# One more batch on a merged projection matrix, and a new order of calls, in a fused conditional projection and gated feed-forward kernel

**Trace summary.** The page is one execution under the profiler, slowest core; times in us unless marked ns, Lnnn a source line. Parts: engine busy times, 40 slices in busy tenths (PEclk is TensorE's granted clock), DMA queues, the critical chain, the costliest instruction groups (busy, mean ns, idle before and its releaser), DMA issues.

```text
span 204.6 us, 2518 instructions
## 1 busy us (share of the span) xinstructions
PE 198.9 (97%) x888; PEld 162.8 (80%) x888; DVE 158.7 (78%) x172; ACT 116.4 (57%) x154; POOL 64.4 (31%) x64
## 2 busy tenths in 40 slices
PE   7899999999999999999999999999999999999994
PEld 5488889888888888888878886888887888888882
DVE  0637799999997725858498699689899978979631
ACT  4570639998787767364756543558357376436000
POOL 2225330004002092845949899620600000000000
PEclk9999999999999999999999999999999999999999
DMA  6899978256341397303223002200000000011232
GB/s 203 304 406 404 404 279 303 84 187 205 103 154 51 116 388 267 104 0 118 91 103 95 9 10 95 106 0 0 2 0 0 3 0 0 0 54 51 103 128 77
DMA packets 8940, 25.59 MB, mean 125 GB/s; under 512 B 1120, under 2 KB 1376, under 8 KB 8800
## 3 DMA queue, kind: packets, MB, share of 16 engines
q1 hardware_dynamic: 8496, 24.78, 33.4%
q10 hardware_dynamic: 432, 0.66, 1.0%
HBM read 23.33 MB, written 2.10 MB: 124 GB/s over the span
## 4 chain that ended last, share of the span: by engine, by line
PE 88%; DVE 4%; DMA 3%; issue 1%; ACT 1%; SPq 1%; DVEq 0%; ACTq 0%
PE q L1134 72%; DMA w<-w_dram 3%; PE q L1149 2%; PE q L1162 2%; PE q L1163 2%; PE q L1143 2%; PE q L1146 2%; DVE w_lo L857 2%; PE q L1192 2%; DVE act L882 2%; PE q L1176 1%; PE q L1177 1%; PE q L1181 1%; SPq L202 0%; DVEq L25 0%
## 5 line engine op out<-in xcount | busy, mean ns | idle before, releaser
L1134 PE MATMUL q<-ft_hi,w_hi 128*128 128x512 f32 x110 | 34.0, 391 | 0.5 <-ACT q L512 0.5
L1134 PE MATMUL q<-ft_lo,w_hi 128*128 128x512 f32 x110 | 33.9, 389 | 0.0
L1134 PE MATMUL q<-ft_hi,w_lo 128*128 128x512 f32 x110 | 33.9, 389 | 0.0
L1134 PEld LDWEIGHTS q<-ft_hi,w_hi 128*128 128x128 f32 x110 | 20.5, 188 | 5.4 <-issue 0.9
L1134 PEld LDWEIGHTS q<-ft_hi,w_lo 128*128 128x128 f32 x110 | 20.6, 188 | 4.3
L857 DVE TENSOR_TENSOR w_lo<-s_raw,w_hi 128x1280 fp32r<-128x1280 f32 x11 | 19.9, 1809 | 5.4 <-ACT w_hi L521 5.4
L1134 PEld LDWEIGHTS q<-ft_lo,w_hi 128*128 128x128 f32 x110 | 20.6, 188 | 4.3
L338 POOL TENSOR_TENSOR s_raw<-s_raw 128x256 f32<-128x256 f32 x11 | 10.4, 946 | 33.7 <-DMA s_raw<-gate_up_dram 33.7
L521 ACT CAST w_hi<-s_raw 128x1280 fp32r<-128x1280 f32 x11 | 14.0, 1269 | 10.1 <-PE q L1134 8.6
L1134 PE MATMUL q<-af_lo,df_hi 128*128 128x512 f32 x70 | 19.5, 390 | 0.0
L1134 PE MATMUL q<-af_hi,df_hi 128*128 128x512 f32 x70 | 19.4, 389 | 0.0
(11 more groups left out here) (119 smaller groups left out, 405.4 us busy)
## 6 DMA issues: line engine op xcount, KB each, us to landing
mask<-mask_dram SPq DMA_DIRECT2D x16, 512.0 KB, 8.1
s_raw<-gate_up_dram SPq DMA_DIRECT2D x11, 512.0 KB, 3.2
g_raw<-gate_up_dram SPq DMA_DIRECT2D x11, 256.0 KB, 5.2
d_raw<-down_dram SPq DMA_DIRECT2D x1, 2816.0 KB, 10.8
xT<-xT_dram SPq DMA_DIRECT2D x8, 256.0 KB, 7.2
yT_dram<-y SPq DMA_DIRECT2D x7, 256.0 KB, 2.0
w<-w_dram ACTq DMA_DIRECT2D x2, 256.0 KB, 4.2
w<-w_dram SPq DMA_DIRECT2D x2, 256.0 KB, 5.9
```

The costliest lines, as they stand in the source:

```text
L1134: return nc.tensor.matmul(out, stationary, moving, start=start, stop=True, skip_group_check=True)
```

**Starting point.**

- median of 3 runs: 206.7 us
- profiled execution: its time, its span: 206.37 us, 204.6 us
- TensorE busy: 198.9 us (97%), 888 matmuls
- VectorE busy: 158.7 us (78%)
- ScalarE busy: 116.4 us (57%)
- GpSimd busy: 64.4 us (31%)
- granted TensorE clock: 1.0 throughout
- DMA: 25.59 MB, mean 125 GB/s

**Reference program.**

```python
h = einsum('bsi,oi->bso', x, W) + b
h = h + einsum('bsi,bio->bso', x, 2*mask - 1) * coeff[:, None, None]
y = (silu(h @ W_gate.T) * (h @ W_up.T)) @ W_down.T
out = x + y          # x: 8 x 128 x 512, mask: 8 x 512 x 512 of int32, W_gate, W_up: 1376 x 512
```

**Patch.** Batch 4 joins M_TYPE and LESS_C, so it is computed as batches 5 to 7 are. All five engines get a new order of calls: coeff is loaded first, x of batch 1 behind the weights, bias ahead of mask 0, and mask 4 ahead of masks 2 and 3; ScalarE and VectorE split x of batch 0, then the weights, then x of batch 1. The up and down stages are reordered too, with the same calls.

```diff
-M_TYPE = (5, 6, 7)
-LESS_C = (5, 6, 7)
+M_TYPE = (4, 5, 6, 7)
+LESS_C = (4, 5, 6, 7)
...
@@ SyncE: loads
+            load_coeff()
             load_x(0)
-            load_x(1)
             load_w(2)
             load_w(3)
-            load_coeff()
+            load_x(1)
+            load_bias()
             load_mask(0)
-            load_bias()
+            load_mask(1)
             load_x(2)
+            load_gate(0)
             load_x(3)
-            load_gate(0)
-            load_mask(1)
+            load_mask(4)
             load_mask(2)
+            load_mask(3)
+            load_gate(1)
             load_x(4)
-            load_gate(1)
-            load_mask(3)
             load_x(5)
-            load_mask(4)
...
@@ GpSimd
             make_sign(0, 1)
+            make_sign(1, 1)
             gate_lo(0)
-            make_sign(1, 1)
             make_sign(2, 1)
             make_sign(3, 1)
             gate_lo(1)
-            make_sign(4, 1)
...
@@ ScalarE
             split_x(0)
-            split_x(1)
             split_w(0)
             split_w(1)
             split_w(2)
             split_w(3)
+            split_x(1)
+            less_c(4, 0)
+            less_c(4, 1)
+            split_x(2)
+            gate_hi(0)
+            split_x(3)
+            m_high(4, 0)
+            split_hT(0)
             less_c(5, 0)
-            less_c(5, 1)
-            split_x(2)
-            split_x(3)
-            gate_hi(0)
-            split_hT(0)
-            split_x(4)
+            m_high(4, 1)
             split_hT(1)
             gate_hi(1)
+            split_x(4)
+            less_c(5, 1)
...
@@ VectorE
             split_x(0)
-            split_x(1)
             split_w(0)
             split_w(1)
+            split_w(3)
+            split_x(1)
             scale_coeff()
-            split_w(3)
             make_sign(0, 0)
+            make_sign(1, 0)
+            add_bias(0)
+            add_bias(1)
             split_x(2)
-            add_bias(0)
-            make_sign(1, 0)
             add_sign(0)
-            add_bias(1)
+            add_sign(1)
+            split_x(3)
+            make_m(4, 0)
+            make_m(4, 1)
             make_sign(2, 0)
-            split_x(3)
+            m_low(4, 0)
             add_bias(2)
-            add_sign(1)
-            split_x(4)
+            make_sign(3, 0)
+            m_low(4, 1)
             split_hT(0)
-            make_sign(3, 0)
             split_hT(1)
             add_sign(2)
             add_bias(3)
-            split_x(5)
-            make_sign(4, 0)
+            split_x(4)
             add_sign(3)
...
@@ TensorE
             project_sign(0)
-            project_w(2)
             project_sign(1)
             transpose_h(0)
+            transpose_h(1)
+            project_w(2)
             project_w(3)
-            transpose_h(1)
             project_sign(2)
             project_sign(3)
+            p1_early(0)
             transpose_h(2)
-            project_w(4)
+            p1_early(1)
             transpose_h(3)
-            project_sign(4)
-            p1_early(0)
-            p1_early(1)
+            project(4)
             p1_late(0)
             p1_late(1)
             p1(2)
             p2(0)
+            p2(1)
             transpose_h(4)
             project(5)
-            p2(1)
             project(6)
...
```

More of the change, by code:

```diff
@@ L243, in store_part @@
                 sp.dma_start(y_d[:, 1, 1, cols], y[7][:, cols]).then_inc(s_stored, 16)
+            load_coeff()
             load_x(0)
-            load_x(1)
             load_w(2)
             load_w(3)
-            load_coeff()
+            load_x(1)
+            load_bias()
             load_mask(0)
-            load_bias()
+            load_mask(1)
             load_x(2)
+            load_gate(0)
             load_x(3)
-            load_gate(0)
-            load_mask(1)
+            load_mask(4)
             load_mask(2)
+            load_mask(3)
+            load_gate(1)
             load_x(4)
-            load_gate(1)
-            load_mask(3)
             load_x(5)
-            load_mask(4)
             load_gate(2)
             load_mask(5)
+            load_x(7)
+            load_x(6)
+            load_gate(3)
+            load_gate(4)
             load_mask(6)
-            load_gate(3)
-            load_x(6)
-            load_gate(4)
             load_mask(7)
@@ L271, in _ @@
             load_gate(6)
-            load_x(7)
             load_gate(7)
@@ L381, in _ @@
             gate_lo(1)
-            make_sign(4, 1)
-            s3(0)
             s1(0)
@@ L386, in _ @@
             s1(1)
+            s3(0)
             s4(0)
@@ L389, in _ @@
             s2(1)
+            s3(1)
             s4(1)
-            s3(1)
+            s2(2)
             s3(2)
-            s2(2)
             s4(2)
+            s3(3)
             s1(3)
             s2(3)
+            s1(4)
             s4(3)
-            s3(3)
-            s1(4)
+            s3(4)
             s2(4)
-            s3(4)
             s4(4)
             s1(5)
+            s2(5)
             s3(5)
-            s2(5)
+            s1(6)
             s4(5)
             s3(6)
-            s1(6)
             s2(6)
@@ L411, in _ @@
             s1(7)
-            s3(7)
             s2(7)
             ds(0)
+            s4(7)
+            s3(7)
             s1(8)
-            s4(7)
+            s3(8)
             s2(8)
-            s3(8)
             s4(8)
+            s1(9)
+            s2(9)
+            s3(9)
+            s4(9)
             ds(1)
[L421 to L424, removed]
+            s3(10)
             s1(10)
-            s4(9)
-            s3(10)
             s2(10)
             s4(10)
+            ds(2)
             ds(3)
@@ L609, in _ @@
             split_w(3)
-            less_c(5, 0)
-            less_c(5, 1)
-            split_x(2)
-            split_x(3)
-            gate_hi(0)
-            split_hT(0)
-            split_x(4)
+            split_x(1)
[6 more added lines that the diff above has]
+            split_hT(0)
+            less_c(5, 0)
+            m_high(4, 1)
             split_hT(1)
             gate_hi(1)
+            split_x(4)
+            less_c(5, 1)
+            gate_hi(2)
             split_x(5)
             split_hT(2)
-            gate_hi(2)
             split_hT(3)
@@ L624, in _ @@
             less_c(6, 0)
+            keep_p1(0)
+            keep_p1(1)
+            split_x(6)
+            m_high(5, 1)
             less_c(6, 1)
-            keep_p1(0)
+            keep_p1(2)
             m_high(6, 0)
-            m_high(5, 1)
-            keep_p1(1)
             gate_hi(3)
-            split_x(6)
+            m_high(6, 1)
+            gate_hi(4)
             take_hT(4)
-            keep_p1(2)
-            m_high(6, 1)
+            split_x(7)
+            less_c(7, 0)
             silu_a(0)
-            less_c(7, 0)
-            gate_hi(4)
-            less_c(7, 1)
             t_high(4)
-            m_high(7, 0)
-            keep_p1(3)
             silu_a(1)
             gate_hi(5)
-            m_high(7, 1)
+            less_c(7, 1)
+            keep_p1(3)
+            take_hT(5)
+            silu_a(2)
             keep_p1(4)
-            split_x(7)
-            silu_a(2)
+            keep_p1(5)
+            m_high(7, 0)
             gate_hi(6)
-            keep_p1(5)
-            take_hT(5)
+            t_high(5)
             silu_a(3)
             gate_hi(7)
-            t_high(5)
             keep_p1(6)
+            m_high(7, 1)
+            take_hT(6)
+            gate_hi(8)
+            keep_p1(7)
+            gate_hi(9)
             silu_a(4)
-            take_hT(6)
-            keep_p1(7)
-            gate_hi(8)
+            t_high(6)
             silu_a(5)
-            gate_hi(9)
-            t_high(6)
+            keep_p1(8)
+            silu_a(6)
+            take_hT(7)
+            gate_hi(10)
             weights_hi(0)
[L663 to L666, removed]
             keep_p1(9)
             t_high(7)
+            keep_p1(10)
             silu_a(7)
             seed(0)
-            keep_p1(10)
             silu_a(8)
@@ L674, in _ @@
             silu_a(9)
-            weights_hi(1)
-            take_u4(0)
             silu_a(10)
             seed(1)
+            take_u4(0)
+            weights_hi(1)
             weights_hi(2)
@@ L682, in _ @@
             seed(2)
+            take_u4(1)
             af0_hi(0)
-            take_u4(1)
+            dform_hi(0)
+            gate_b(1)
             take_u2(2)
             weights_hi(3)
-            gate_b(1)
             take_u4(2)
@@ L691, in _ @@
             take_u2(3)
-            af0_hi(1)
-            take_u4(3)
             gate_b(2)
             seed(4)
+            take_u4(3)
+            take_u2(4)
+            gate_b(3)
             weights_hi(5)
-            take_u2(4)
-            dform_hi(0)
-            gate_b(3)
+            af0_hi(1)
             take_u4(4)
@@ L708, in _ @@
             af0_hi(2)
-            gate_b(5)
             weights_hi(7)
```

(159 more changed lines are left out.)

**Effect.** Change in run time: +1.8%.

The changed kernel takes 210.13 us (median of 4 runs, 209.82 to 210.82) against 206.67 us: ratio 1.018, 95% interval 1.0164 to 1.0195. It is 3.5 us slower, outside the range of the prediction and on its other side.

A forecast was written before the change was run, and what follows sets the result against it. TensorE was taken to bound the kernel nearly everywhere. 206.7 - 1.9 (eight products gone) + 0.4 (start) + 0.1 (added work that doesn't fit idle time) = 205.3 us, range 204.3 to 206.6.

The forecast's parts named there:

- eight products of 0.23 us go from it: Batch 4's products with its sign matrix, 30.38 to 32.31 us, leave TensorE, nothing added there: minus 1.9 us off the end.
- if mask 4 lands early enough: Condition for most of VectorE's added 3.6 us to fit into its 5.5 us idle between 6.79 and 23.07 us.
- The start: First products: project_w(0) gains about 0.5 us, waits for x of batch 1 and mask 1 cost 0.9 us; net plus 0.4.
- The work added on VectorE and ScalarE: Batch 4's merged-matrix work, about 3.6 us net on VectorE, mostly fits early idle time; 0.1 us allowed for the rest.
- The later reordering: The new order of calls in the later stages, taken as neutral, with no term in the sum.
- The strongest way to the other side: Mask 4, x of batch 4 late; VectorE's 3.6 us fall where 94% busy, TensorE waits 2 us more: 207.4 us; slower 0.09.

**Why the prediction was wrong.**

The forecast was 205.3 us, 1.4 us faster; measured were 210.13 us, 3.5 us slower (ratio 1.018, interval 1.0164 to 1.0195).

**The main cause.** The load of mask 4 was put ahead of masks 2 and 3, into the buffer of mask 1, and it waits until mask 1 has been used. The one load queue issues in the order of its list, so it stood still from 10.2 to 16.3 us, the transfers fell to 232 GB/s between 16.3 and 22.5 us, and masks 2 and 3 came late for TensorE. With a buffer of its own for mask 4, and nothing else changed, the kernel took 207.09 us instead of 210.13 us: 3.0 us less, of the 4.3 us that this buffer and the old order of the first loads and splits gave back together. In the kernel before, mask 4 waits for the same buffer with masks 2 and 3 ahead of it, and is issued at 17.26 us; with its new place in the list it is issued at 16.27 us. So mask 4 gained 1.0 us, and mask 2, issued by 8.6 us before, was issued from 18.3 us on. The Trainium skill (DMA: Bandwidth & Descriptors, Rules for kernel authors) advises to issue a transfer early and to wait on its semaphore late, so that its fixed cost is overlapped. No run here shows that fixed cost by itself; what the trace shows is that the earlier place in the list made the issue of mask 4 hardly earlier, since a wait of 6.1 us stood ahead of it, and that this wait delayed loads that did not need the buffer.

**The prediction's steps, one by one.**

- TensorE is the bound, and eight products of 0.23 us go from it: right as to the work, 880 matmuls instead of 888. That the 1.9 us come off the end is not shown. With a buffer of its own for mask 4 and the old start, and batch 4 still on its merged matrix, the kernel took 205.87 us, 0.8 us less than before; but the first product common to both kernels behind batch 4 (p1_late(0)) starts only 0.07 us earlier there than before (33.67 us instead of 33.74 us), so the gain comes behind it, and up to it nearly all of the 1.9 us is lost again.
- Mask 4, of which the prediction says that the added work fits "if mask 4 lands early enough": this is the step that failed, with the largest single loss. The wait of its load for the buffer of mask 1, and the loads that stand behind it in the queue, have no term in the sum; they were put at nothing without a reason. With a buffer of its own for mask 4 the time fell by 3.0 us. That masks 1 and 4 share a buffer stands in the program, and the trace of before shows SyncE waiting for it too, with masks 2 and 3 already issued.
- The start, taken as 0.5 us won and 0.9 us lost, net 0.4 us: a term that was sized too small. The first product started at 6.84 us instead of 6.79 us, so nothing was won: ScalarE could split x of batch 0 only at 5.56 us (4.33 us before, 4.38 us with the old order of the first loads and splits), and so made the high parts of W no earlier. x of batch 1 kept the second weight product waiting until 11.22 us and, by its low part, the one after it until 11.94 us (10.41 and 10.64 us before). With x of batch 1, coeff and bias loaded, and x and W split, in their old order the kernel took 208.45 us, 1.7 us less than the changed kernel; with the buffer for mask 4 in, the same edit was worth 1.2 us (207.09 to 205.87 us). Of the 6.0 us lost up to p1_late(0), 3.0 us go with the buffer (37.93 to 34.92 us), 1.2 us with the old start on top of it (to 33.67 us), and about 1.9 us are there with both. So some 3 us fall on this term, where 0.4 us were forecast.
- The work added on VectorE and ScalarE, taken as 0.1 us: nothing contradicts it. From 32.31 to 66.30 us TensorE idles no more than before, though VectorE is busy for 32.78 us instead of 31.87 us.
- The later reordering as neutral: behind p1_late(0) the changed kernel won 0.7 us, half a microsecond of it a wait of TensorE that is gone.
- The strongest way to the other side was named as mask 4 and x of batch 4 coming too late for VectorE's idle time, with TensorE waiting later, in the stretch where VectorE is busiest. Mask 4 did come late: VectorE idled 3.07 us for its second half. But TensorE did not wait in that later stretch. The loss lay ahead of it, in masks 2 and 3, which the load of mask 4 had held up.

**What adds up.** Alone, the buffer gives back 3.0 us and the old start 1.7 us; together they give 4.3 us. Against the kernel with both, the changed kernel is 4.3 us slower; that kernel is 0.8 us faster than before; 4.3 - 0.8 = 3.5 us, the measured loss. What stays open is the 1.9 us by which the sign product of batch 2 is still late with both edits (24.98 us instead of 23.07 us). 0.4 us of it is there at the sign product of batch 0; the other 1.5 us come up where TensorE waits for sign matrix 1 and for the h of the first transposes, which the new order of products puts right behind one another. No run separated these.

**What to carry to other kernels.**

Before a load is moved forward in a queue, read what its buffer waits for at the new place: the wait holds every load behind it. In the kernel before, the same wait for mask 1's buffer cost nothing that the trace shows: SyncE issued nothing from 13.5 to 17.3 us, but the transfers already issued went on at 401 to 418 GB/s from 12 to 20 us. In the changed kernel they ran out, at 149 GB/s from 16 to 18 us. The same was seen in a compute list: with mask 4 moved ahead of masks 2 and 3 in the kernel before, VectorE stood 8.0 us at an operation that waited for mask 2, and the split of x behind it, whose data was there, stood with it. So add a buffer, or move the load behind those that need no wait, before work is taken off the engine that sets the pace.

**What the runs showed of the hardware that was not expected.**

One misplaced load cost 9.8 us in the kernel before, when mask 4 was loaded ahead of masks 2 and 3 and the rest was left as it was. After 7.2 us without a product TensorE came back at half its clock. The windows of that run (us, busy time of TensorE, of its weight load, of VectorE, ScalarE and GpSimd, granted clock, DMA share, GB/s):

```profile
24.00:25.00 1.00, 0.00 (x0) 0.00 (x0) 0.00 (x0) 0.00 (x0) 0.00 (x0) 1.00 0.98 369
25.00:26.00 1.00, 0.00 (x0) 0.00 (x0) 0.00 (x0) 0.00 (x0) 0.00 (x0) 0.79 1.03 404
26.00:27.00 1.00, 0.00 (x0) 0.00 (x0) 0.14 (x1) 0.00 (x0) 0.00 (x0) 0.50 1.07 420
...
31.00:32.00 1.00, 1.00 (x4) 0.81 (x3) 0.43 (x1) 0.00 (x0) 0.00 (x0) 0.50 0.27 96
32.00:33.00 1.00, 1.00 (x6) 0.77 (x6) 0.00 (x0) 0.00 (x0) 0.97 (x1) 0.80 0.34 131
33.00:34.00 1.00, 1.00 (x8) 0.86 (x7) 0.00 (x0) 0.59 (x2) 0.07 (x1) 1.00 0.99 319
```

The granted clock fell to 0.50 (1.2 of 2.4 GHz) while TensorE was idle and rose again between 32 and 33 us. At the low level the products of 512 columns followed each other at 0.43 us instead of 0.23 us: from 28.21 to 32.77 us they took 4.6 us for what takes about 2.5 us at the full clock, a second price of 2 us on top of the wait. The Trainium skill (TensorE: Matmul & The Clock Gate, What's actually happening) says that the clock is gated by how busy the engine has recently been, down to half; these rows agree. In the changed kernel the waits from the first weight product on were short, 0.92 us at most, and the clock stayed at 1.00 in every window shown of it.
